# Second aggregation of a two-layer graph network: 96 instead of 65 columns streamed in each product

**Profiler page.** One profiled execution on the slowest core, in us unless ns is written; L12 is line 12 of the kernel. 1 busy time (PEld: TensorE's weight loads), 2 busy tenths in 40 slices (PEclk: granted clock), 3 DMA queues, 4 the chain that ended last, 5 costly groups with the idle time before them and its releaser, 6 DMA issues. The chain is left out here.

```text
span 3792.0 us, 52528 instructions
## 1 busy us (share of the span) xinstructions
PE 2405.4 (63%) x14640; PEld 1726.4 (46%) x14641; DVE 1788.8 (47%) x3833; ACT 589.4 (16%) x1108; POOL 1399.4 (37%) x1375
## 2 busy tenths in 40 slices
PE   0374544453657777765646644777776289989897
PEld 0233322231534444434546324666665278877333
DVE  0375556654456666665866633111111666673001
ACT  0150112221411111112310010111111000002221
POOL 0111777775037777771000002777776100000000
PEclk9977666665555555555558655555555555559998
DMA  0496111111043333324518201222224022220000
GB/s 26 63 221 163 38 38 38 37 36 30 11 148 96 94 94 96 95 79 129 158 39 268 69 0 27 60 58 59 60 58 51 5 58 69 69 62 17 0 0 9
DMA packets 145383, 258.24 MB, mean 68 GB/s; under 512 B 51608, under 2 KB 73385, under 8 KB 145094
## 3 DMA queue, kind: packets, MB, share of 16 engines
q1 hardware_dynamic: 92742, 166.46, 15.4%
q0 software_dynamic: 52608, 91.35, 11.2%
HBM read 164.35 MB, written 96.50 MB: 69 GB/s over the span
## 5 line engine op out<-in xcount | busy, mean ns | idle before, releaser
L824 POOL DMA_INDIRECT by_src<-payS,RS_row x464 | 477.6, 1029 | 322.4 <-DVE payS L806 174.4
L1454 POOL DMA_INDIRECT g_g<-table,g_idx x464 | 441.3, 951 | 381.0 <-DVE g_oh L1510 239.2
L2210 POOL DMA_INDIRECT by_dst<-payD,RD_row x416 | 431.0, 1036 | 179.0 <-issue 131.1
L1490 PE MATMUL g_psR<-ertab,g_ohT 64*128 x928 | 216.6, 359 | 165.7 <-DVE lg L1527 160.2
L1490 PEld LDWEIGHTS g_psR<-ertab,g_ohT 64*128 64x128 f32 x928 | 206.3, 325 | 211.6 <-issue 211.6
L1589 PE MATMUL a_ps<-rows,a_val 128*128 x1248 | 286.0, 421 | 18.9 <-DVE a_val L1603 18.8
L1589 PEld LDWEIGHTS a_ps<-rows,a_val 128*128 128x128 f32 x1248 | 272.0, 330 | 53.1 <-issue 53.1
L1525 DVE TENSOR_TENSOR g_sum<-g_g,g_psR 128x32 f32<-128x32 f32 x116 | 21.8, 188 | 468.4 <-DMA g_g<-table,g_idx 468.4
L1483 PE MATMUL g_psT<-ident,g_oh 128*64 128x128 f32 x928 | 228.1, 427 | 15.3 <-DVE g_oh L1510 15.3
L1603 DVE SCALAR_TENSOR_TENSOR a_val<-a_nodes,keyD,lg 128x128 f32 x632 | 175.3, 346 | 93.7 <-issue 93.4
L357 PE MATMUL S_hps<-S_hoh 128*64 128x64 bf16 x416 | 33.0, 244 | 276.2 <-DVE S_hoh L343 276.2
(11 more groups left out here) (457 smaller groups left out, 4664.4 us busy)
## 6 DMA issues: line engine op xcount, KB each, us to landing
by_src<-unset POOLq DMA_DIRECT2D x8, 3770.0 KB
l_rows<-by_src SPq DMA_DIRECT2D x58, 520.0 KB, 3.5
a_rows<-by_src SPq DMA_DIRECT2D x58, 520.0 KB, 4.4
rows<-by_dst_h SPq DMA_DIRECT2D x78, 292.0 KB, 2.8
by_dst_h<-g_g SPq DMA_DIRECT2D x116, 146.0 KB
RS_line<-line_src SPq DMA_DIRECT2D x60, 256.0 KB, 3.3
lineD<-line_dst SPq DMA_DIRECT2D x60, 256.0 KB, 3.7
RD_line<-line_edge SPq DMA_DIRECT2D x54, 256.0 KB, 3.3
```

Of the source, the lines that this page charges most:

```text
L824: nc.gpsimd.indirect_dma_start(out=E.ss_rows, out_offset=bass.IndirectOffsetOnAxis(ap=R.row[:, par, j:j + 1], axis=0), in_=pay[:, par, j, ...
L1454: nc.gpsimd.indirect_dma_start(out=g[:, par, j, :], out_offset=None, in_=E.table1, in_offset=bass.IndirectOffsetOnAxis(ap=idx[:, par, j:j ...
L1490: last = nc.tensor.matmul(psR[:, j], ohT[:, par, j], E.ertab[:, bass.ds(b, 1), :], start=True, stop=True)
L2210: nc.gpsimd.indirect_dma_start(out=E.sd_rows, out_offset=bass.IndirectOffsetOnAxis(ap=R.row[:, par, j:j + 1], axis=0), in_=pay[:, par, j, ...
```

**Timings so far.**

| what | value |
|---|---|
| time, median of 3 | 3796.31 us (3794.21 to 3797.26) |
| the profiled execution's own time | 3793.74 us |
| its span in the trace | 3792.0 us |
| TensorE, products of the second aggregation (L1589) | 1248 records, 3057.6 to 3398.4 us, busy 286.0 us, mean 421 ns |
| VectorE, values (L1603) | 632 instructions, busy 175.3 us; idle before them 93.7 us, 93.4 of it "issue" |
| VectorE, additions (L1615) | 78 instructions, 697 ns each (median) |
| TensorE, opening of a PSUM buffer (L1585) | 156 instructions of 260 columns, median 408 ns |

**Computes.**

```python
h = jnp.maximum(_layernorm(x, axis=-1), 0.0)
x = x + _L0_gnn_ref(h, edge_index, edge_attr_16, ...)
h = jnp.maximum(_layernorm(x, axis=-1), 0.0)
x = x + _L1_gnn_ref(h, src, dst, ...)

def _L1_gnn_ref(x, src, dst, fc_w, attn_l, attn_r, ...):
    feat = (x @ fc_w.T).reshape(n, nh, dh)              # 3125 nodes, 8 heads
    e = jax.nn.leaky_relu(el[src] + er[dst], NEG_SLOPE)
    ez = jnp.exp(e - emax[dst])
    alpha = ez / denom[dst]
    msg = alpha[:, :, None] * feat[src]
    rst = jax.ops.segment_sum(msg, dst, num_segments=n)  # 53125 edges
    ...
```

**Modification.** Each product streams 96 columns, from the first float of a tile's row on, so it also reads the 8 unused floats of the row and the first 23 of the next; the results land in columns 65 to 95 of the PSUM slot, which nothing reads. The opening matmuls cover 4 x 96 columns instead of 4 x 65. The row buffer grows by 23 floats at the end of each of its three parts, which VectorE sets to zero once.

```diff
-    NT, H, W, V = E.NT, 8, E.RH, B + 1
+    NT, H, W, V, SW = E.NT, 8, E.RH, B + 1, E.SW
...
-                        sp.dma_start(rows[:, u], hd[:, bass.ds(t0, WIN), :]).then_inc(s_in[u], 16)
+                        sp.dma_start(rows[:, u, 0:WIN * W].rearrange("p (t f) -> p t f", f=W), hd[:, bass.ds(t0, WIN), :]).then_inc(s_in[u], 16)
...
-                            nc.tensor.matmul(psA[u][:, k:k + 4, 0:V], zero[:, 0:P], zero[:, 0:4 * V], start=True, stop=False)
+                            nc.tensor.matmul(psA[u][:, k:k + 4, 0:SW], zero[:, 0:P], zero[:, 0:4 * SW], start=True, stop=False)
...
-                            nc.tensor.matmul(psA[u][:, bass.ds(at[WIN + j], 1), 0:V], val[:, u, j],
-                                             rows[:, u, bass.ds(at[j], 1), 0:V], start=False, stop=False)
+                            nc.tensor.matmul(psA[u][:, bass.ds(at[WIN + j], 1), 0:SW], val[:, u, j],
+                                             rows[:, u, bass.ds(at[j] * W, SW)], start=False, stop=False)
...
+                nc.vector.memset(rows[:, :, WIN * W:], 0.0)
...
-        w1s = E.rows1[:, :, :, :].rearrange("p u t f -> p (u t f)")[:, 0:8 * P].rearrange("p (k c) -> p k c", k=2)
+        w1s = E.rows1[:, :, :].rearrange("p u f -> p (u f)")[:, 0:8 * P].rearrange("p (k c) -> p k c", k=2)
...
+    E.SW = 96
...
-            E.rows1 = sb1("rows1", [P, 3, WIN, E.RH], F32)
+            E.rows1 = sb1("rows1", [P, 3, WIN * E.RH + E.SW - E.RH], F32)
```

**Effect.** Change in run time: +0.16%.

The changed kernel takes 3802.69 us (median of 17 runs, 3796.26 to 3807.68) against 3796.29 us before (17 runs beside them, 3791.89 to 3800.68). The ratio is 1.0016, 95% interval 1.0008 to 1.0023: slower by about 6 us.

What follows compares the result with a forecast made beforehand. The prediction took VectorE to fill the second aggregation; a faster TensorE saving 1 and 2 us, plus 0.1 for the memset, gave about -2 us. It forecast 3794 us, 8 in 10 between 3786 and 3803.

Steps and rivals of the forecast that it cites:

- VectorE fills the stage, and a faster TensorE saves next to nothing: Second aggregation, 345 of 3792 us: VectorE's work fills it; faster TensorE saves perhaps 1 us there, about 2 behind last window.
- The products' extra columns hide behind the weight load: Product matmuls: each record takes the longer of weight load and streaming, so 96 streamed columns hide behind 128 weight columns.
- The 217 ns of the prediction: Predicted spacing of records in a run of sixteen products, from (3.67 - 0.42)/15.
- streaming adds to the weight load, for +65 us: Opposite case for products at a low clock: 52 ns more on 1248 records, 3861 us; no separate chance given.
- The clock will rise for much of the stage: TensorE's clock in the second aggregation: streamed share about 3840 of 5240 cycles lifts it from 0.50; TensorE then waits for VectorE.
- The 3 us that the sum took off: Savings from a faster TensorE: 1 us within the second aggregation and 2 us behind its last window.
- If the clock stays low, 0 to +8 us: Low-clock case: wider openings add 0.2 us a window to TensorE, with about that much slack; no separate chance given.

**Why the prediction was wrong in its direction.**

The prediction was 3794 us, within 0.2% of before and if anything 2 us faster; measured is 3802.69 us, +6 us, within 0.2% (1.0016) and inside the range of 3786 to 3803, but on the other side.

**Main cause of the measured time.** TensorE stayed at the 1.2 GHz level, and there a window in which it waits for nothing grew from 4.21 to 4.46 us, past the 4.39 us that VectorE needs. That is 0.07 us for each of 78 windows, 5.3 us, the growth of the stage between the two profiles. The opening matmuls are 0.20 of the 0.25 us (384 streamed columns instead of 260, twice), the start of each run of products 0.05. The sum closes on VectorE's side: its idle time before the additions grew from 23.5 to 28.9 us, and no other term of its cycle moved. With the openings alone at 96 columns that window was 4.41 us and the kernel within its noise of the one before (ratio 1.0004, interval 0.9995 to 1.0013). So the openings used up the slack (the stage grew by 1.6 us), and most of the 5.3 us came when the products were widened too. The wider products without the wider openings were not tried. With the openings alone at 128 columns every addition waited for TensorE and the ratio was 1.0051.

**VectorE fills the stage, and a faster TensorE saves next to nothing: right.** With 128 columns everywhere the granted clock averaged 0.80, a run of sixteen records took 2.21 us instead of 3.7, and the time was that of before (1.0000, interval 0.9991 to 1.0010). The waits told it beforehand: VectorE's 27 waits for TensorE were as long as its 50 waits for its own issue, 0.30 us.

**The products' extra columns hide behind the weight load: right but for the first record of a run.** At the low clock fourteen of the fifteen distances in a run were 213 ns with 65, 96, 112 and 128 columns alike. The 217 ns of the prediction is a mean that takes in the first distance, and that one grew from 271 to 321 ns. This 0.05 us a window was left out. That streaming adds to the weight load, for +65 us, did not happen, and the rows already spoke against it: 8 streamed columns stood at 216 ns beside 128 weight columns, and 128 streamed ones at 220 beside 64. The overlap itself is read from these distances; why the first record stands outside it no run shows.

**The clock will rise for much of the stage: this is the step that failed.** I took it from the first aggregation, where the clock rose from 0.50 to 0.91 after four busy microseconds, and from a streamed share of 3840 in 5240 cycles. With 96 columns the mean was 0.51, and 0.52 in a second profile; with 112 it was 0.75, with 128 it was 0.80. The analogy set a stretch with a record of 64 streamed columns every 111 ns (36 in 4 us) beside a stage with a record of 96 columns every 217 ns. The trace of the kernel before also held a case of the other kind, which I did not weigh: between the two aggregations TensorE worked off three products of 448 float32 columns (six records) in 5.0 us, paused 1.03 us and went on so three more times, at a clock of 0.50 from 2140 to 2180 us (timeline first; then windows of TensorE: busy, records, clock, DMA share, GB/s):

```profile
2154.90 1.85 PE L1305 MATMUL n_psO<-acc,wvl 64*128 x2 [1.03 <-DVE n_z L1388]
2156.55 1.70 PE L1306 MATMUL n_psO<-h0T,n_cen 64*128 x2
2158.18 1.75 PE L1298 MATMUL n_psS<-acc,n_sel 68*64 x2
2160.96 1.85 PE L1305 MATMUL n_psO<-acc,wvl 64*128 x2 [1.03 <-DVE n_z L1388]
```

```profile
2152.00:2156.00 4.00, 2.97 (x5) 0.50 0.00 0
2156.00:2160.00 4.00, 3.93 (x6) 0.50 0.00 0
```

These matmuls work on 64 or 68 rows and not on 128, so they settle nothing for the products of this stage, but they were a reason to doubt the rise. The 3 us that the sum took off hung on this step. A rise that rests on one example at the other end of the scale should have had even odds at most, and the case without it should have been worked out as carefully as the one with it. The Trainium skill (TensorE: Matmul & The Clock Gate, the part on the HAM clock gate) puts the high clock down to how busy the engine has been. Busy records are not that measure here: TensorE's were 96 of 100 us before and 100.00 of 100 us after the change, both at 0.50.

**If the clock stays low, 0 to +8 us: right in mechanism and size.** The sentence named the openings (+0.2 us a window) and the slack (about as much; 4.39 - 4.21 = 0.18 us). Had it been the main case, with the 0.05 us that it lacked, the sum would have read 4.21 + 0.20 + 0.05 = 4.46 against 4.37 to 4.39, +5 to +7 us. That the measured time lies in the stated range is owed to this case and not to the one that the forecast was made from.

**What to carry to other kernels.**

When two engines share a stage at nearly the same pace, write down the free cycle of each, without its waits, and add the change's cost to the one it touches: costs are free up to the gap and count in full beyond it. A change that buys a higher clock must be priced at the clock of the rows before, too, and its benefit must be sought where the engine is waited for; here the other engine set the pace, so even the successful version gained nothing. Look at small helper instructions for what a wider stream costs. Here the openings, with a weight load of 99 ns, paid for every added column (two of them took 0.20 us more for 124 columns each), while in a run of products only the first record paid (0.05 us).

**What the runs showed of the hardware.**

- TensorE can be busy by its records for a whole stage at a granted clock of 0.50. What changed the clock was the width of the streamed operands, at the same number of instructions: 65 columns 0.50, 96 columns 0.51 and 0.52, 112 columns 0.75, 128 columns 0.80 (means over the stage, openings and products widened together). Widening the openings alone, to 512 columns, left it at 0.50, with TensorE's records covering 340.00 of 340 us. Widening the products alone was not tried.
- In a run of sixteen float32 products' records with 128 weight columns at 0.50, the starts are 213 ns apart whether 65, 96, 112 or 128 columns are streamed. Only the first record grows by more than 5 ns: 476, 529, 556 and 582 ns.
- A clock that rose did not last where VectorE set the pace. With 96 columns it rose once in the first profile, at about 3254 us. Sixteen records then took 2.16 us instead of 3.73, TensorE idled 0.82 and 1.09 us before openings, and by 3262 us the clock was back at 0.50. That the idle time brought the fall is my reading of this order; no run tests it:

```profile
3254.64 2.16 PE L1589 MATMUL a_ps<-rows,a_val 128*128 x16
...
3257.75 0.49 PE L1585 MATMUL a_ps<-a_zero 1*128 1x384 bf16 x2 [0.82 <-issue]
...
3258.81 2.31 PE L1589 MATMUL a_ps<-rows,a_val 128*128 x16 [0.57 <-DVE a_val L1603]
...
3262.35 0.81 PE L1585 MATMUL a_ps<-a_zero 1*128 1x384 bf16 x2 [1.09 <-issue]
```
